# Residuals added by an identity product, a sixth expert's ups before the gate weights, and new orders and fills in the attentions

### Which function is being tuned?

```python
def reference(x, ctx_1024, mask_BxS2_bk0, mask_BxSxS2_bk1, ...):
    # x (4, 256, 128), ctx (4, 512, 128); 16 heads of 8; all float32
    x = x + _L0_xattn_ref(_layernorm(x), ctx_1024, mask_BxS2_bk0, ...)   # cross attention, normed q and k heads, key mask
    x = x + _L0_ffn_ref(_layernorm(x), ...)                              # self attention + top-2 mixture of 8 experts, see below
    x = x + _L1_xattn_ref(_layernorm(x), ctx_1024, ctx_1024, mask_BxSxS2_bk1, ...)   # cross attention, full mask
    x = x + _L1_ffn_ref(_layernorm(x), ...)                              # top-1 mixture of 8 experts, gelu, hidden 512
    return x

def _L0_ffn_ref(src, ...):
    x = _ln(src + _attention(src, ...), ln1_g, ln1_b)
    ff = _moe(x, ...)          # softmax gates, top 2 of 8, relu, hidden 256
    return _ln(x + ff, ln2_g, ln2_b)
```

### What does the change do?

The residual goes into the output bank by a product of the identity with `XB`, started before the turned attention is there, and the output product accumulates onto it; VectorE's addition (`project_out`) is gone, the norm reads its tokens out of PSUM, and where a copy is needed later VectorE makes it after the statistics. In the first mixture six experts' ups instead of five are issued before the gate weights are used, with one fill ahead of the sixth instead of five fills after the fifth, and the gates are turned, and the biases added, earlier. In the first attention one more turn is made at the start, piece 10 goes from VectorE to ScalarE, and some fills are dropped. In the third attention the first rows are turned before the next maxima, the turn that was late is made a step earlier, four value steps and one transpose of tokens come after the last score step, and fills are set anew.

```diff
@@ -20,8 +20,8 @@
 UNITS = H // HU
 E = 8
 BANK = 512
-BIASES = (7, 4)
-UPS, HIDDEN = (5, 4), 5
+BIASES = (5, 4)
+UPS, HIDDEN = (6, 4), 5
 
 
 
@@ -44,10 +44,10 @@
 PIECES_FIRST = 3
 TURN_BANKS = 4
 UNIT_BY_DVE = 2
-TAIL_FILLS = ((0, 2, 1), (0, 1, 1), (0, 2, 0))
+TAIL_FILLS = ((0, 2, 0), (0, 1, 0), (0, 2, 0))
 NORM_FILLS = ((9, 3, 5), (10, 0), (3, 9, 2, 6), (1,))
 RAW = 2
-GATE_FILLS = 5
+GATE_FILLS = {5: 1}
 QUARTERED_FROM = 0
 
 ISQ = DH ** -0.5
@@ -84,7 +84,7 @@
         self.tiles = nk // self.steps
         self.pv_done, self.o_ready, self.ot_ps = shared.pv_done, shared.o_ready, shared.ot_ps
         self.rd_ready, self.norm_done, self.att_ps = shared.rd_ready, shared.norm_done, shared.att_ps
-        self.att_ready, self.out_ps, self.out_done = shared.att_ready, shared.out_ps, shared.out_done
+        self.att_ready, self.out_ps, self.residual_ready = shared.att_ready, shared.out_ps, shared.residual_ready
         s = lambda what: sem(f"{name}_{what}")
         self.proj_ps = [s("k_proj_ps"), s("q_proj_ps")]
         self.hi_ready = [s("k_hi_ready"), s("q_hi_ready")]
@@ -114,7 +114,7 @@
         self.att_ps = sem("att_ps")
         self.att_ready = sem("att_ready")
         self.out_ps = sem("out_ps")
-        self.out_done = sem("out_done")
+        self.residual_ready = sem("residual_ready")
 
 
 class GateSemaphores:
@@ -281,7 +281,7 @@
         var_ready, rs_ready, norm_out = sem("norm_var_ready"), sem("norm_rs_ready"), sem("norm_out")
         turn_ps, turned = sem("norm_turn_ps"), sem("norm_turned")
         centring_ready = sem("centring_ready")
-        centred_ps, centred_sb, res_ready = sem("centred_ps"), sem("centred_sb"), sem("res_ready")
+        centred_ps, centred_sb = sem("centred_ps"), sem("centred_sb")
         WO2_TURNED, WO2_CENTRED, RES_TURNED, TOKENS_CENTRED, RS_ROWS = 1, 2, 3, 4, 5
         xn_ready, up_scaled = sem("normed_tokens_ready"), sem("up_scaled")
 
@@ -296,25 +296,25 @@
              (1, 2, 0, 6), (1, 3, 0, 7)),
             ((1, 0, 0, 4), (1, 1, 0, 5), (1, 2, 0, 6), (1, 3, 0, 7)),
         )
-        ACT_MOVES = ((1, 2, 3, 4, 5, 7, 6, 9, 8, 11),
+        ACT_MOVES = ((1, 2, 3, 4, 5, 7, 6, 9, 8, 11, 10),
                      (0, 1, 3, 4, 6, 5, 7),
                      (0, 2, 1, 3))
-        DVE_MOVES = ((0, 10),
+        DVE_MOVES = ((0,),
                      (2,),
                      ())
-        ACT_MOVED = ((10, 10, 10, 10, 10, 10, 10, 10, 10, 10, 10, 10, 10, 10, 10, 10),
+        ACT_MOVED = ((10, 10, 11, 11, 11, 11, 11, 11, 11, 11, 11, 11, 11, 11, 11, 11),
                      (7, 7, 7, 7),
                      (4, 4, 4, 4, 4, 4, 4, 4))
-        DVE_MOVED = ((1, 1, 1, 1, 1, 1, 1, 2, 2, 2, 2, 2, 2, 2, 2, 2, 2, 2, 2, 2, 2, 2, 2, 2),
+        DVE_MOVED = ((1, 1, 1, 1, 1, 1, 1, 1, 1, 1, 1, 1, 1, 1, 1, 1, 1, 1, 1, 1, 1, 1, 1, 1),
                      (1, 1, 1, 1, 1, 1, 1, 1),
                      (0, 0, 0, 0, 0, 0, 0, 0, 0, 0, 0, 0))
-        TURNS_MADE = ((6, 8, 9, 11, 12, 14, 15, 17, 18, 20, 21, 23, 23, 24, 24, 24),
+        TURNS_MADE = ((8, 8, 9, 11, 12, 14, 15, 17, 18, 20, 21, 23, 23, 24, 24, 24),
                       (6, 7, 8, 8),
-                      (5, 7, 9, 11, 11, 12, 12, 12))
-        LATE_TURNS = ({12: 24}, {}, {1: 8, 4: 12})
-        VALUES_MADE = ((0, 0, 0, 0, 1, 2, 3, 4, 5, 6, 7, 8, 9, 11, 12, 16),
+                      (5, 7, 9, 11, 12, 12, 12, 12))
+        LATE_TURNS = ({12: 24}, {}, {1: 8})
+        VALUES_MADE = ((0, 0, 0, 0, 1, 2, 3, 4, 5, 6, 7, 8, 8, 11, 12, 16),
                        (0, 2, 4, 8),
-                       (0, 2, 4, 6, 8, 8, 12, 16))
+                       (0, 2, 4, 6, 8, 8, 8, 16))
         EVACUATED = ((16, 24, 30, 32),
                      (4, 6, 8, 8),
                      (6, 10, 14, 16))
@@ -378,8 +378,8 @@
                 return FREE_BANKS[s]
             return (4, 5, 7)[s % 3]
 
-        TOKENS_EARLY = ({14: (0, 1)}, {3: (0, 1)}, {6: (0,), 7: (1, 2)})
-        FILLS = {(0, 0): 3, (0, 2): 3, (0, 5): 1, (0, 6): 1, (0, 7): 1, (0, 8): 1, (0, 9): 1, (1, 0): 2, (1, 2): 2, (2, 1): 3, (2, 3): 2}
+        TOKENS_EARLY = ({14: (0, 1)}, {3: (0, 1)}, {6: (0,), 7: (1,)})
+        FILLS = {(0, 0): 3, (0, 2): 2, (0, 7): 1, (0, 8): 1, (0, 9): 1, (1, 0): 2, (1, 2): 2, (2, 1): 3}
         VALUE_BANK = (6, 6, 6, 3)
         TOKEN_BANK = ((0, 1, 2, 6), (0, 1, 2, 6), (2, 7, 6, 0))
         FREE_BANKS = {12: 0, 13: 1, 14: 4, 15: 5}
@@ -844,12 +844,11 @@
                 for u in range(UNITS):
                     normalise(i, u)
 
-            def project_out(i, res, dst):
+            def projected_out(i):
+
                 a = A[i]
                 dve.wait_ge(a.out_ps, a.turn)
-                V.tensor_tensor(dst[:, 0:a.qt, :], PS[:, 2, 0:a.qt * D].rearrange("p (t d) -> p t d", d=D), res[:, 0:a.qt, :],
-                                ALU.add).then_inc(a.out_done, 1)
-                dve.wait_ge(a.out_done, a.turn)
+                return PS[:, 2, 0:a.qt * D].rearrange("p (t d) -> p t d", d=D)
 
             def gates(m, meanwhile):
                 g0, g1, g2, g3 = (g[:] for g in gl)
@@ -947,19 +946,21 @@
             dve.wait_ge(mst_blank, 1)
             operands_and_maxima(0)
             dve.wait_ge(loaded["middle_rows"], 16)
-            link(V.tensor_tensor(XB[:], X[:], pack["bo0"].unsqueeze(1).to_broadcast([P, 2, D]), ALU.add))
+            V.tensor_tensor(XB[:], X[:], pack["bo0"].unsqueeze(1).to_broadcast([P, 2, D]), ALU.add).then_inc(A[0].residual_ready, 1)
             normalised(0)
-            project_out(0, XB, X)
-            norm(N[1], X, XN)
+            tokens = projected_out(0)
+            variance(N[1], tokens)
+            count(V.tensor_copy(X[:, 0, :], tokens[:, 0, :]))
+            normalise_tokens(N[1], tokens, XN)
+            dve.wait_ge(norm_out, N[1].tiles_before + N[1].tiles)
             rest_part(1, 0)
             rest_part(1, 1)
             low_part(1, 0)
             low_part(1, 1)
             operands_and_maxima(1)
-            link(V.tensor_tensor(XB[:, 0, :], XN[:, 0, :], pack["bo1"], ALU.add))
+            V.tensor_tensor(XB[:, 0, :], XN[:, 0, :], pack["bo1"], ALU.add).then_inc(A[1].residual_ready, 1)
             normalised(1)
-            project_out(1, XB, XB)
-            norm(N[2], XB, XN)
+            norm(N[2], projected_out(1), XN)
             dve.wait_ge(loaded["last"], 16)
 
             dve.wait_ge(turn_ps, N[2].turns_before + 1)
@@ -974,16 +975,16 @@
             dve.wait_ge(rs_ready, N[3].i + 2)
             link(V.scalar_tensor_tensor(X[:, 0, :], XN[:, 0, :], rs[:, 0:1], X[:, 0, :], ALU.mult, ALU.add))
             norm(N[4], X, XN)
-            V.tensor_tensor(XB[:, 0, :], X[:, 0, :], pack["bo2"], ALU.add).then_inc(res_ready, 1)
+            V.tensor_tensor(XB[:, 0, :], X[:, 0, :], pack["bo2"], ALU.add).then_inc(A[2].residual_ready, 1)
             rest_part(2, 1)
             low_part(2, 1)
             values(2, 3)
             dve.wait_ge(mask1_ready, 2)
             operands_and_maxima(2)
             normalised(2)
-            dve.wait_ge(res_ready, 1)
-            project_out(2, XB, X)
-            variance(N[5], X)
+            tokens = projected_out(2)
+            variance(N[5], tokens)
+            count(V.tensor_copy(X[:, 0, :], tokens[:, 0, :]))
             dve.wait_ge(rs_ready, N[5].i + 2)
             gates(M[1], scaled_tokens)
             scaled_up(M[1], 1)
@@ -1200,10 +1201,11 @@
                 build(0, 4, 6)
                 build(0, 6, 8)
                 turn_step(0, 2)
+                build(0, 8, 10)
                 turn_step(0, 3)
-                build(0, 8, 10)
                 turn_step(0, 4)
                 build(0, 10, 12)
+                turn_step(0, 5)
 
             def start_self():
                 build(1, 0, 2)
@@ -1221,10 +1223,12 @@
                 turn_step(2, 1)
                 pe.wait_ge(mask1_ready, 3)
                 score_banks(2, 0)
+                bank_left(2, 7)
+                keep_warm(3, 7)
+                turn_step(2, 2)
                 turn_step(2, 3)
-                turn_step(2, 2)
-
-            STARTED = (5, 4, 4)
+
+            STARTED = (6, 4, 4)
 
 
             def attention(i):
@@ -1255,6 +1259,8 @@
                 for t in range(a.qt):
                     last = nc.tensor.transpose(PS[:, 0, t * P:(t + 1) * P], att[:, t, :], ident)
                 last.then_inc(a.att_ps, 1)
+                pe.wait_ge(a.residual_ready, a.turn)
+                mm(PS[:, 2, 0:a.qt * D], ident, XB[:, 0:a.qt, :], start=True, stop=False, skip_group_check=True)
                 keep_warm(TAIL_FILLS[i][2])
                 if i == 2:
                     pe.wait_ge(centred_sb, RES_TURNED)
@@ -1262,7 +1268,8 @@
                     mm(PS[:, 5, 0:P], centring[:], resT[:], start=True, stop=False, skip_group_check=True)
                 pe.wait_ge(a.att_ready, a.turn)
                 for t in range(a.qt):
-                    last = mm(PS[:, 2, t * D:(t + 1) * D], attT[:, t * P:(t + 1) * P], pack[f"wo{i}"], start=True, stop=True)
```

(11 more changed lines are left out.)

### What does the profiler show before the change?

The page is one execution under the profiler, slowest core; times in us unless marked ns, Lnnn a source line. Parts: engine busy times, 40 slices in busy tenths (PEclk is TensorE's granted clock), DMA queues, the critical chain, the costliest instruction groups (busy, mean ns, idle before and its releaser), DMA issues.

```text
span 132.6 us, 3023 instructions; the slowest of 8 cores (131.4 to 132.6 us)
## 1 busy us (share of the span) xinstructions
PE 118.5 (89%) x1158; PEld 67.5 (51%) x1158; DVE 79.3 (60%) x244; ACT 74.4 (56%) x178; POOL 32.6 (25%) x70
## 2 busy tenths in 40 slices
PE   7997889897999998989798899996769997999992
PEld 2564332332232434644453589843235564799992
DVE  1416846799999244159834566454789631587720
ACT  4476754986889742257871175024255782189910
POOL 8969999950000000246000100020000000100000
PEclk9999977999999999999999999999999999999999
DMA  4589986000000000000356999800000000000000
GB/s 112 140 182 208 274 164 219 29 0 0 5 2 0 0 5 0 0 0 30 122 90 120 216 390 358 293 23 2 0 0 5 0 5 0 0 5 2 0 0 20
DMA packets 7486, 10.02 MB, mean 76 GB/s; under 512 B 680, under 2 KB 4784, under 8 KB 7472
## 3 DMA queue, kind: packets, MB, share of 16 engines
q1 hardware_dynamic: 7056, 9.44, 26.6%
q10 hardware_dynamic: 416, 0.39, 1.0%
HBM read 9.37 MB, written 0.46 MB: 74 GB/s over the span
## 4 chain that ended last, share of the span: by engine, by line
PE 68%; DVE 16%; ACT 10%; issue 4%; DVEq 0%; POOL 0%; ACTq 0%; POOLq 0%
PE PS L1016 12%; PE PS L1178 9%; PE PS L1336 9%; PE PS L1323 8%; PE PS L1156 5%; PE PS L1116 5%; DVE mst L800 4%; PE PS L1071 4%; DVE junk L794 3%; DVE mst L798 3%; ACT prob L590 3%; PE PS L1107 2%; PE PS L1138 2%; PE PS L1191 1%; PE PS L1004 1%
## 5 line engine op out<-in xcount | busy, mean ns | idle before, releaser
L590 ACT ACTIVATE prob<-PS 128x512 f32<-128x512 f32 x56 | 30.3, 595 | 11.1 <-PE PS L1156 10.8
L1016 PE MATMUL PS<-warm 128*128 128x512 bf16 x104 | 29.9, 403 | 1.6 <-POOL warm L454 0.9
L798 DVE TENSOR_REDUCE mst<-PS 128x1 bf16<-128x512 f32 x32 | 20.0, 682 | 3.7 <-PE PS L1116 3.6
L436 POOL TENSOR_TENSOR rs<-mv,minus_half 128x1 f32<-128x1 f32 (+1 forms) x5 | 2.9, 579 | 74.7 <-DVE mv L720 74.7
L1178 PE MATMUL PS<-prob,Vop 128*9 128x128 f32 (+1 forms) x320 | 16.6, 317 | 0.8 <-ACT prob L590 0.4
L1016 PEld LDWEIGHTS PS<-warm 128*128 128x128 bf16 x104 | 10.3, 106 | 11.9 <-issue 3.3
L1156 PE MATMUL PS<-Qop,Kop 64*128 64x128 bf16 (+1 forms) x160 | 11.1, 239 | 2.4 <-DVE Qop L809 1.8
L1336 PE MATMUL PS<-w2s,hid 128*128 128x128 f32 x96 | 12.6, 278 | 0.0
L1116 PE MATMUL PS<-Kop,Qop 64*128 64x512 bf16 (+1 forms) x64 | 11.2, 370 | 1.1 <-ACT Qop L576 0.6
L900 DVE TENSOR_TENSOR hid<-hid,PS 128x256 f32<-128x256 f32 x24 | 9.7, 420 | 4.1 <-ACT hid L634 2.6
L634 ACT ACTIVATE hid<-PS,w1s 128x128 f32<-128x128 f32 x40 | 10.8, 362 | 1.6 <-PE PS L1323 1.6
(11 more groups left out here) (209 smaller groups left out, 166.2 us busy)
## 6 DMA issues: line engine op xcount, KB each, us to landing
w1s<-in_w SPq DMA_DIRECT2D x1, 2064.0 KB, 11.8
w2s<-in_w SPq DMA_DIRECT2D x1, 2048.0 KB, 17.9
w1s<-in_w SPq DMA_DIRECT2D x1, 1032.0 KB, 11.3
w2s<-in_w SPq DMA_DIRECT2D x1, 1024.0 KB, 14.9
Kop<-kept_k SPq DMA_DIRECT2D x12, 64.0 KB
pack_middle_rows<-in_middle_rows SPq DMA_DIRECT2D x1, 584.0 KB, 9.3
pack_middle<-in_middle SPq DMA_DIRECT2D x1, 448.0 KB, 7.5
kept_k<-kparts SPq DMA_DIRECT2D x1, 384.0 KB, 2.5
```

The costliest lines, as they stand in the source:

```text
L590: S.activation(prob[:, u % 2, (2 * k + s % 2) * BANK:(2 * k + s % 2 + 1) * BANK], PS[:, score_place(i, s), :], ACT.Exp, scale=a.exp_scale) ...
L798: V.tensor_reduce(mst[:, g, b, column:column + 1], PS[:, bank, :], AX.X, ALU.max).then_inc(a.turn_done, 1)
L1016: mm(PS[:, bank, :], repeated(P), repeated(BANK), start=True, stop=True)
```

### What were the times without the change?

| | |
|---|---|
| Median of 3 runs | 134.05 us (134.02 to 140.03) |
| Profiled execution | 134.43 us, span of its slowest core 132.6 us |
| TensorE products busy | 118.5 us, 89% |
| VectorE busy | 79.3 us, 60% |
| ScalarE busy | 74.4 us, 56% |
| GpSimd busy | 32.6 us, 25% |
| Fills (L1016) | 104, 29.9 us busy |
| Spans of the 8 cores | 131.4 to 132.6 us |
| Mean granted clock | 0.987 on the slowest core, 0.999 or 1.000 on the others |

### What happened to the run time?

Change in run time: +3.6%.

The changed kernel took 138.86 us in the median of 4 runs (138.62 to 138.94), the kernel before beside it 137.04 us (134.02 to 140.25). The ratio that was reported is 1.0362, with a 95% interval of 1.0332 to 1.0392: slower. It sets the changed kernel's runs, in all of which some cores had a lowered TensorE clock, against the two runs of the kernel before near 134.0 us and leaves out its two others, at 140.03 and 140.25 us, so it is no comparison at equal clocks.

A forecast was written before the change was run, and what follows sets the result against it. The prediction took the kernel as one chain of dependent stages, mostly on TensorE (89% busy). Its terms of 0.6, 0.6 and 1.1 us summed to 2.3, counted as 1.9: 134.05 - 1.9 = 132.15 us, predicted 132.1, range 131.0 to 133.5.

The forecast's parts named there:

- the granted clock: Whole kernel: fewer fills lower the clock more widely, doubling some 5 us of products, near 136 us; over 2% slower 0.03.
- The residuals: After the first two output products: VectorE's additions of 0.42 and 0.29 us go, identity products cost nothing; 0.6 us saved.
- reads out of PSUM: In the norms after the first two output products: a cost of 0.1 us, taken off the 0.7 us saving.
- The gates: First mixture: one fill and the sixth expert's up cover the gate weights' wait in place of five fills; 0.6 us saved.
- The attentions: First attention: a piece moved to ScalarE and new turns, 0.5 us; third: earlier turned rows and exponentials, 0.3 us; together 1.1.

### Why was the prediction wrong?

It gave 132.1 us, a range of 131.0 to 133.5, and slower by over 2% a chance of 0.03; measured were 138.86 us. The step that failed is the granted clock, which its sum put at nothing.

**The main cause: the granted clock of TensorE falls to 0.81 in the first mixture and stays there.** On the changed kernel's slowest core it went from 1.00 to 0.81 between 78 and 79 us of the span, on pairs of cores together, and full and lowered cores of the same executions took 130.5 and 136.8 us in the median: 6.3 us, against some 1.1 us saved. Real data at this place can do it: in the kernel before, five products of zeros filled the wait for the gate weights, and when they were given real data, in the same place and of the same size, all 5 executions fell, that is had at least one pair of cores at the lower clock (140.2 to 141.5 us), while none of 13 of the kernel before did beside them. The change removed four of those five fills of zeros and put the four real products of a sixth expert's ups in their place. On that same chip the changed kernel fell in 2 of 4 executions and the first mixture's part alone in 1 of 4, while the kernel before and the change without that part fell in none of 23. So the fall comes in the first mixture, and on that chip it came only with the part of the change made there. That it came for want of the zeros is likely but not shown: zeros read from a whole tile, as the real data was, were not tried, and with four fills of zeros put back, 4 of 6 executions still fell on another chip, against 6 of 6 without them.

**How often depends on the chip.** The kernel before can fall as well: it did in none of 13, none of 19 and 5 of 7 executions on three chips, and took 140.0 and 140.3 us in two of its 4 runs of the measurement. So 1.036 is the changed kernel with lowered cores against the one before without them, and it doesn't say how much of the fall in all 5 recorded executions is the change's and how much the chip's. At equal clocks the changed kernel is faster: 130.5 against 131.6 us on full cores, 136.8 against 138.3 on lowered ones. One of the three runs that the prediction started from stood at 140.03 us; it took 134.05 as its base and gave those 6 us no place in the sum.

**The step that failed outright: the clock.** The prediction feared it only for having fewer fills, as if an idle engine were the danger: the clock, at 0.7 in two slices of one core, would fall in more stretches and double some 5 us of products, to near 136 us. Here the clock fell while TensorE was 100% busy, with VectorE at 0.95 to 1.00 and 310 GB/s of weights arriving, not to half but to 0.81, and it stayed there for the last 58 us of the span. The Trainium skill, page "TensorE: Matmul & The Clock Gate", Part 1: The HAM clock gate, names such a limiter, at 13/16 of the clock, tripped by real data and not by zeros.
**The residuals, forecast at 0.6 us, brought 0.1 at most.** That VectorE's additions of 0.42 and 0.29 us would go and that the identity products would hide was right. That their time would reach the end was wrong: the nine and ten fills ahead of the norms' transposes are in TensorE's order, and they ended later than the normed tokens were ready. On core 0 of both kernels the output product starts at 50.02 us and the first transposes at 53.40, though their tokens' scaling starts at 52.42 us where it started at 52.87. The stretch from the turned attention to the tokens of the next stage stayed at 4.23 us (4.30 before) and 3.25 us (3.25). With two fills fewer in each norm, the transposes followed 0.43 and 0.33 us sooner and full cores took 130.6 us where they took 131.25 with all the fills. The 0.1 us taken for reads out of PSUM was 0.13 and 0.06 us, as the scaling of the two norms became that much longer.

**The gates, forecast at 0.6 us, were right:** the first mixture took 10.57 us at full clock where it took 11.22. It is also the part of the change that went with the fall of the clock.

**The attentions, forecast at 1.1 us, brought 0.4.** In the first attention, VectorE's chain up to its last added row did become 0.43 us shorter (25.28 against 25.71), but the turned attention came no sooner (32.95 against 32.96); the piece it gave away takes ScalarE 0.69 us, and why the shorter chain was no gain was not tried. In the third, VectorE's wait of 0.63 us for the turned rows became 0.46, where 0.3 us less was forecast, and the first exponentials came 0.17 us sooner after the tokens. Without the gap before them the last ones gained another 0.2; the value steps put behind cost nothing, as the last values were out 0.75 us after the last exponential in both kernels.

At full clock the terms sum to 1.1 us where 1.9 were counted, and 134.0 less 1.1 would be 132.9 us. That is an estimate from cores at full clock. The only two executions of the changed kernel in which no pair fell took 133.78 and 134.12 us, as one or two cores had a mean clock of 0.987 and the slowest core counts; the kernel before took 134.08 us in the median beside them. So even there no run lay inside the range, and it was the clock's 6 us that made the kernel slower.

### What carries over to other kernels?

Products of zeros and products of real data are not the same to the clock: with all eight cores at work, five products changed from zeros to real data at the busiest place of this kernel made every execution fall. Before zeros are replaced by real work at such a place, ask what the load does to the clock, and read span and clock of every core in several executions and on more than one chip. Compare kernels at equal clocks before a difference is put down to an edit. And when an engine off TensorE gets faster, count the fills ahead of TensorE's next dependent instruction: a fixed number of them is a fixed delay.

### What did the runs show of the hardware that was not expected?

- A granted clock of 0.81 that sets in within one microsecond, on pairs of neighbouring cores at once, and isn't given back within the kernel: it is still there at the end, 58 us later on the slowest core. f32 products of 128 columns took 313 ns in the mean where they took 278.
- It depends on what the products read: five 128x512 bf16 products, 1.24 us in all, given real data for zeros, turned no fall in 13 executions into 5 of 5 on one chip.
- Which pairs fall differs between executions of one kernel: cores 2 to 7 in one, cores 0, 1, 6 and 7 in the next, one pair alone in others. And chips differ: one and the same kernel fell in none of 13, none of 19 and 5 of 7.
- Another fall, on a single core: in one execution of the changed kernel with four fills of zeros put back, core 5 stood at half the clock (1.2 GHz) from about 19 to 35 us and took 136.0 us, while the others took 130.6 to 131.8. The kernel before had an execution with a single slow core too (137.25 us, a mean clock of 0.95 on that core); where in its span the clock fell is not known.

```profile
16.00:20.00 4.00, 3.49 (x31) 1.47 (x35) 1.71 (x4) 2.33 (x5) 3.94 (x8) 0.84 0.88 191
20.00:24.00 4.00, 4.00 (x24) 0.94 (x26) 2.71 (x6) 2.15 (x4) 3.94 (x3) 0.50 1.01 329
28.00:40.00 12.00, 11.24 (x89) 3.13 (x85) 9.73 (x19) 9.18 (x18) 3.50 (x3) 0.68 0.00 1
```
